# First attention of an eight-layer megakernel: the band table's copy moved on VectorE, transposes and value products in blocks of four, eight idle products

## The chip, the cores and the metric

One Trainium2 chip runs the program on all 8 of its cores, and every core executes the same instruction streams. The time is the device time in microseconds of the slowest core. TensorE (PE), VectorE (DVE), ScalarE (ACT) and GpSimd (POOL) each follow a stream of their own in program order, and SyncE (SP) issues the loads. They meet only at semaphores.

## The reference: what is computed

The whole program is four attention layers and four feed-forward layers, one after the other, on `x` of 4 x 512 x 128, with a context `ctx_1024` of 4 x 77 x 128. The change lies in the first attention, and in how a table of the fourth layer is prepared:

```
x = x + _L0_xattn_ref(_layernorm(x, axis=-1), ctx_1024, ctx_1024, Wq, bq, Wk, bk, Wv, bv, Wo, bo, mask, padding)
x = x + _L0_ffn_ref(_layernorm(x, axis=-1), gate_w, Wg, Wu, Wd)
x = x + _L1_xattn_ref(...)
x = x + _L1_ffn_ref(...)      # six local-attention layers, windows of 32
...
```

In the first attention 512 queries of a core attend to 77 keys with 16 heads of 8 features each: scores with a mask, softmax over the keys, the product with the values, an output projection with a bias, and the residual. The local attention of `_L1_ffn_ref` masks its scores with a band; the kernel keeps that band as a constant table.

## The kernel before

Each core holds `X` as 128 features x 512 tokens in SBUF for the whole run. The work of a layer is written as one function per engine (`l0x_tensor`, `l0x_scalar`, `l0x_vector`, `l0x_pool` for the first attention), and the order on each engine is that of the calls. Nothing reorders it.

The first attention works on four tiles `t` of 128 queries. For each tile:

- PE computes the scores of the 16 heads in three PSUM banks (L267 the scores, L268 the mask added through a product with the identity). Part 0 is the first 12 heads in two banks, part 1 the last 4 heads. Banks are reused, so parts of later tiles wait on `l0_sub`.
- DVE takes the negated maxima (L378, L380) and subtracts them while it copies the scores to SBUF (L382, L384): that is `l0x_shift`. ACT takes the exponentials (L333). DVE adds them up and inverts the sums (L389, L391): `l0x_sums`. POOL multiplies by the inverse, 8 heads at a time (L444); for the last 8 heads of the last tile DVE does it (L418).
- PE transposes the probabilities of four heads at a time (`l0x_turn`, L279, four transposes into one PSUM bank, group `m` of 4). Groups alternate between two banks, and a group waits until the group two before it has been copied out. ACT copies a bank to SBUF (`l0x_turned`, L337); the last two groups of the last tile go to banks 0 and 1 and are copied by DVE (L421).
- PE multiplies with the values (`l0x_pv`, L290, four products of 32 output rows each). ACT copies the context of two tiles (`l0x_context`, L342), PE projects it (`l0x_out`, L297), DVE adds bias and residual (L425). After the second half the layer norm of the next layer starts (L117, `ln2_tensor`).

The order on PE before the change is one loop over the 16 groups, a transpose group and, two groups behind it, a value product group:

```python
for i in range(4 * NT + 2):
    if i < 4 * NT:
        l0x_turn(pe, i // 4, i % 4)
    ...
    if i >= 2:
        l0x_pv(pe, (i - 2) // 4, (i - 2) % 4)
```

Between the last value products and the second projection, PE computes keys and values of the third layer (`l1x_keys_tensor`, L656, L658), and ACT copies those (L664, L667) ahead of the second context.

DVE, after the query projection is copied (L404), does the early work of two later layers: `l1x_early_vector` (L712 to L717) and `l1f_early_vector` (L1122, L1123). The second waits for the loads of the rotary table and of the band table, the last of the constants on SP's queue, zeroes a column and casts the band table from float32 to bfloat16:

```python
def l1f_early_vector(dve):
    dve.wait_ge(l1_const, 16 * 2)
    dve.memset(before(0), 0.0).then_inc(p_y, 1)
    dve.tensor_copy(BANDS[:, :], BANDS32[:, :]).then_inc(p_pre, 1)
```

Only `l1f_tensor`, the fourth layer, reads that table. `keep_warm(pe, n, bank)` issues `n` products of 128x128 with 128 columns whose result nobody reads (L161).

Of the kernel before, what the change touches and what calls it, by code (L numbers as in the profile page):

```python
# [60 lines left out]
def build(nc, a, out):  # L61

    with ExitStack() as ctx:
# [3 lines left out]
        def sem(name):  # L67
            return ctx.enter_context(nc.semaphore(name))
# [88 lines left out]
        def keep_warm(pe, n, bank=0):  # L157


            for _ in range(n):  # L160
                pe.matmul(PS[:, bank, 0:P], CENTER, CENTER, start=True, stop=True)  # L161
# [32 lines left out]
        def ln2_pool(pool, k, n=T):  # L194
# [37 lines left out]
        HB = 6  # L232
        S_FIRST, S_LAST = [(0, 1), (3, 4), (1, 2), (3, 4)], [2, 0, 0, 1]
        X_TURN, X_PV, X_WO = [5, 6], [7, 2], [3, 4]
        (l0_set, l0_proj, l0_k, l0_kb, l0_v, l0_q, l0_mask, l0_score, l0_max, l0_sub, l0_exp, l0_rc, l0_nrm, l0_turn, l0_pt,
         l0_pv, l0_cx, l0_wo) = [sem("l0_" + n) for n in "set proj k kb v q mask score max sub exp rc nrm turn pt pv cx wo".split()]

        def first_scores(t):
            b0, b1 = S_FIRST[t]
# [13 lines left out]

        def l0x_score(pe, t, part):
            if t == 1:
                pe.wait_ge(l0_k, 1)
                pe.wait_ge(l0_v, 1)
            if (t, part) == (1, 1):
                pe.wait_ge(l0_sub, 1)
            elif t == 2:  # L260
                pe.wait_ge(l0_sub, (2, 4)[part])
            elif t == 3:
                pe.wait_ge(l0_sub, (3, 5)[part])
            for n in range(*((0, 2), (2, 3))[part]):
                h0, h1 = HB * n, min(HB * n + HB, H0)
                o = PS[:, (*S_FIRST[t], S_LAST[t])[n], 0:(h1 - h0) * S2]
                pe.matmul(o, XM_Q[:, t * P:(t + 1) * P], XM_KB[:, h0:h1, :], start=True, stop=False)  # L267
                mm = pe.matmul(o, IDB[:, :], over(XM_MQ[:, t, :], h1 - h0), start=False, stop=True)  # L268
            mm.then_inc(l0_score, 1)

        def l0x_turn(pe, t, m):
            if t == NT - 1 and m >= 2:
                pe.wait_ge(l0_rc, 3 * NT + 1)
            else:
                pe.wait_ge(l0_nrm, 2 * t + m // 2 + 1)
                if 4 * t + m >= 2:
                    pe.wait_ge(l0_pt, 4 * t + m - 1)
            for s in range(4):
                mm = pe.transpose(PS[0:S2, turn_bank(t, m), s * P:(s + 1) * P], XM_L[t][:, 4 * m + s, :], IDF[:, :])  # L279
            mm.then_inc(l0_turn, 1)  # L280
# [18 lines left out]
        def l0x_tensor(pe):  # L299
            ln2_tensor_center(pe, LN_L0X, X)  # L300
            pe.wait_ge(l0_loaded, 16 * 6)
            pe.matmul(PS[:, 3, 0:S2], L0W[:, 1, :], CT[:, :], start=True, stop=True).then_inc(l0_proj, 1)
            pe.matmul(PS[0:S2, 4, 0:P], CT[:, :], L0W[:, 2, :], start=True, stop=False)
            pe.matmul(PS[0:S2, 4, 0:P], ONEROW[0:1, 0:S2], BVROW[:, :], start=False, stop=True).then_inc(l0_proj, 1)
            ln2_tensor_var(pe, LN_L0X)
            pe.wait_ge(const_loaded, 16)
            ln2_tensor_out(pe, LN_L0X)
            pe.matmul(PS[:, 5, :], L0W[:, 0, :], xn, start=True, stop=True).then_inc(l0_proj, 1)

            pe.wait_ge(pool_const, 3)  # L310
            pe.wait_ge(l0_mask, 2)
            pe.wait_ge(l0_kb, 1)
            pe.wait_ge(l0_q, 1)
            for t in range(3):
                l0x_score(pe, t, 0)
                l0x_score(pe, t, 1)
            l0x_score(pe, 3, 0)
            for i in range(4 * NT + 2):
                if i < 4 * NT:
                    l0x_turn(pe, i // 4, i % 4)  # L320
                if i == 2:
                    l0x_score(pe, 3, 1)
                if i >= 2:
                    l0x_pv(pe, (i - 2) // 4, (i - 2) % 4)
                if i == 11:
                    l0x_out(pe, 0)
            l1x_keys_tensor(pe)
            l0x_out(pe, 1)

        def l0x_exp(act, t, part):  # L330
            act.wait_ge(l0_sub, 2 * t + part + 1)
# [12 lines left out]
        def l0x_scalar(act):  # L344
            ln2_scalar(act, LN_L0X)
            act.wait_ge(l0_proj, 1)
            act.activation(XM_K, PS[:, 3, 0:S2], ACT.Identity, bias=L0B[:, 1:2]).then_inc(l0_k, 1)
            act.wait_ge(l0_proj, 2)
            act.wait_ge(l0_set, 1)
            for m in range(4):  # L350
                at = m * (QW + DK0)
                ins = act.activation(XM_VB_HEADS[0:S2, :, at:at + DK0], PS[0:S2, 4, 0:P].rearrange("p (s f) -> p s f", s=NQ)[
                    :, :, m * DK0:(m + 1) * DK0], ACT.Copy)
            ins.then_inc(l0_v, 1)
            l1x_weights_scalar(act)
            for t in range(2):
                l0x_exp(act, t, 0)
                l0x_exp(act, t, 1)
            for t in range(2):
                l0x_turned(act, t, 0)  # L360
                l0x_turned(act, t, 1)
                l0x_exp(act, t + 2, 0)
                l0x_turned(act, t, 2)
                l0x_turned(act, t, 3)
                l0x_exp(act, t + 2, 1)
            for m in range(4):
                l0x_turned(act, 2, m)
                if m == 1:
                    l0x_context(act, 0)
            l0x_turned(act, 3, 0)  # L370
            l0x_turned(act, 3, 1)
            l1x_keys_scalar(act)
            l0x_context(act, 1)
# [19 lines left out]
        def l0x_vector(dve):  # L393
# [9 lines left out]
            dve.wait_ge(l0_proj, 3)  # L403
            dve.tensor_scalar(XM_Q, PS[:, 5, :], L0B[:, 0:1], DK0 ** -0.5, ALU.add, ALU.mult).then_inc(l0_q, 1)  # L404
            l1x_early_vector(dve)
            l1f_early_vector(dve)
            l0x_shift(dve, 0)
            l0x_shift(dve, 1)
            l0x_sums(dve, 0)
# [1 line left out]
            l0x_sums(dve, 1)  # L411
            l0x_shift(dve, 3)
            l1x_weights_vector(dve)
            l0x_sums(dve, 2)
            l0x_sums(dve, 3)
            t = NT - 1
# [12 lines left out]
        def l0x_pool(pool):  # L429
            pool.memset(XM_VB, 0.0).then_inc(l0_set, 1)  # L430
            pool.wait_ge(pool_const, 3)
            ln2_pool(pool, LN_L0X)
            pool.wait_ge(l0_loaded, 16 * 6)
            pool.wait_ge(l0_k, 1)
            pool.tensor_tensor(XM_KB.rearrange("p (m s) k -> p m s k", s=NQ),
                               XM_K.rearrange("p (m s k) -> p m s k", m=1, s=1).to_broadcast([P, 4, NQ, S2]),
                               HMASK[:, :].rearrange("p (s m o) -> p m s o", s=NQ, o=1).to_broadcast([P, 4, NQ, S2]), ALU.mult).then_inc(l0_kb, 1)
            l1x_early_pool(pool)
            for i in range(2 * NT - 1):
                t, r = i // 2, slice(8 * (i % 2), 8 * (i % 2) + 8)  # L440
                if i % 2 == 0:
                    pool.wait_ge(l0_rc, 3 * t + 3)
                x = XM_L[t][:, r, :]
                pool.tensor_tensor(x, x, along(XM_RS[:, t, r], S2), ALU.mult).then_inc(l0_nrm, 1)  # L444
# [1635 lines left out]
```

## Time and profile before

| | us |
|---|---|
| median of 3 runs | 900.78 |
| lowest, highest | 898.74, 902.63 |
| the profiled execution | 901.31 |
| its span on the slowest core (core 6) | 899.5 |
| spans of all 8 cores | 888.4 to 899.5 |
| PE busy, share of the span | 89% |
| DVE, ACT, POOL busy | 66%, 56%, 43% |

The page's busy shares are averages over eight layers with different limits; the change touches about 40 us of the 900. The page is of one execution on the slowest core. Of a timeline row the first number is the start in microseconds from the start of the span, the second the duration; x is the number of instructions merged into it, and the bracket is the engine's idle time before it with what ended it. A product of float32 counts twice in x, as it runs in two passes. "PEclk" is the granted clock of TensorE as a share of 2.4 GHz, so that 0.50 is 1.2 GHz.

### The profile page before, as it was taken

What the parts mean: (1) busy time and instruction counts of PE and PEld (TensorE: products, weight loads), DVE (VectorE), ACT (ScalarE), POOL (GpSimd) and SP (SyncE); (2) the same over time, 40 slices, a digit from 0 to 9 for tenths busy, and PEclk for the clock granted to TensorE, in tenths of its full rate; (3) what the DMA queues carried; (4) which work ended last, traced back from release to release, by engine and by line L of the source; (5) the groups of instructions that cost most, each with busy time, mean ns of one, the idle gap of its engine ahead of it and who ended that gap; (6) DMA issues with size and microseconds to landing.
All of it is one profiled execution on the core that took longest, in us unless ns stands there. A gap on an engine that the chain in (4) does not pass through costs nothing.

```text
span 899.5 us, 18319 instructions; the slowest of 8 cores (888.4 to 899.5 us)
## 1 busy us (share of the span) xinstructions
PE 800.6 (89%) x7165; PEld 515.1 (57%) x7174; DVE 592.1 (66%) x1176; ACT 507.8 (56%) x911; POOL 387.2 (43%) x480
## 2 busy tenths in 40 slices
PE   7689987799989899999899898999768999988998
PEld 5364373356556555656565665556647644653487
DVE  1738765588878878787888788787512244347544
ACT  1426413477777777777777777777521352126552
POOL 3225414665757566665657575666306000000000
PEclk9879999799999999999999999999876699999999
DMA  7400000121113112210311221111106000500000
GB/s 214 140 1 1 0 2 0 36 71 54 25 49 83 54 48 55 77 55 25 107 55 25 57 75 54 49 49 37 42 1 207 1 0 1 186 2 2 1 0 7
DMA packets 20976, 43.78 MB, mean 49 GB/s; under 512 B 7613, under 2 KB 10780, under 8 KB 19996
## 3 DMA queue, kind: packets, MB, share of 16 engines
q1 hardware_dynamic: 20892, 42.62, 16.4%
q8 instruction: 57, 0.93, 0.4%
q14 instruction: 27, 0.22, 0.1%
HBM read 31.47 MB, written 0.13 MB: 35 GB/s over the span
## 4 chain that ended last, share of the span: by engine, by line
PE 51%; DVE 23%; issue 9%; ACT 7%; POOL 6%; DMA 2%; SPq 1%; DVEq 0%; POOLq 0%; ACTq 0%
PE PS L972 7%; DVE ARENA L1147 6%; PE PS L161 5%; PE PS L1431 5%; PE PS L1426 5%; PE PS L952 5%; POOL ARENA L1224 2%; PE PS L1008 2%; DVE ARENA L1150 2%; PE PS L935 2%; PE PS L1009 2%; POOL ARENA L1217 2%; DMA BANDS<-c_bands 2%; PE PS L981 2%; PE PS L129 2%
## 5 line engine op out<-in xcount | busy, mean ns | idle before, releaser
L1217 POOL TENSOR_TENSOR ARENA<-ARENA 128x256 f32<-128x256 f32 x192 | 135.5, 730 | 87.6 <-DVE ARENA L1147 87.5
L972 PE MATMUL PS<-WQKV,Y 128*128 128x512 f32 x288 | 152.2, 630 | 11.1 <-DVE ARENA L1147 6.4
L145 POOL TENSOR_TENSOR LN_R<-LN_S,NHALF 128x2 f32<-128x2 f32 (+1 forms) x32 | 22.1, 698 | 283.1 <-DVE LN_S L140 283.0
L1147 DVE TENSOR_TENSOR ARENA<-PS,ARENA 128x1024 f32<-128x1024 f32 x96 | 117.1, 1220 | 9.6 <-ACT ARENA L1065 9.2
L1205 POOL TENSOR_TENSOR ARENA<-ARENA 128x384 f32<-128x384 f32 x96 | 78.5, 829 | 58.3 <-DVE ARENA L1110 58.3
L1224 POOL TENSOR_TENSOR ARENA<-ARENA 128x512 f32<-128x512 f32 x96 | 98.6, 1053 | 1.9 <-ACT ARENA L1058 0.6
L1065 ACT ACTIVATE ARENA<-PS 128x512 f32<-128x512 f32 x96 | 57.3, 597 | 61.4 <-PE PS L972 61.4
L972 PEld LDWEIGHTS PS<-WQKV,Y 128*128 128x128 f32 x288 | 47.2, 191 | 50.6 <-issue 22.5
L981 PE MATMUL PS<-IDF,ARENA 128*128 128x128 f32 x384 | 59.3, 288 | 12.2 <-ACT ARENA L1079 8.1
L1028 ACT ACTIVATE ARENA<-PS 128x512 f32<-128x512 f32 x96 | 57.6, 600 | 22.2 <-PE PS L935 22.2
L1108 DVE TENSOR_REDUCE ARENA<-ARENA 128x4 f32<-128x384 f32 x96 | 52.1, 543 | 20.8 <-ACT ARENA L1023 20.6
L1150 DVE TENSOR_REDUCE ARENA<-ARENA 128x8 f32<-128x512 f32 x96 | 64.9, 676 | 0.0
L1101 DVE TENSOR_REDUCE ARENA<-PS 128x4 f32<-128x384 f32 x96 | 51.9, 540 | 15.4 <-PE PS L925 14.2
L1105 DVE TENSOR_TENSOR ARENA<-PS,ARENA 128x384 f32<-128x384 f32 x96 | 53.6, 558 | 10.4 <-DVE ARENA L1101 0.9
L161 PE MATMUL PS<-LN_W 128*128 128x128 f32 x396 | 59.5, 306 | 0.0
L161 PEld LDWEIGHTS PS<-LN_W 128*128 128x128 f32 x396 | 56.1, 220 | 1.5 <-issue 0.4
L935 PE MATMUL PS<-IDF,ARENA 64*128 64x64 f32 x768 | 45.0, 237 | 13.5 <-ACT ARENA L1028 12.9
L981 PEld LDWEIGHTS PS<-IDF,ARENA 128*128 128x128 f32 x384 | 42.8, 144 | 23.9 <-POOL ARENA L1224 17.9
L952 PEld LDWEIGHTS PS<-ARENA,MOEW 128*64 128x64 f32 x1536 | 50.0, 143 | 10.9 <-ACT ARENA L1028 9.2
L935 PEld LDWEIGHTS PS<-IDF,ARENA 64*128 64x128 f32 x768 | 32.1, 139 | 41.9 <-issue 25.5
L952 PE MATMUL PS<-ARENA,MOEW 128*64 128x64 f32 x1536 | 55.1, 230 | 0.7 <-ACT ARENA L1028 0.7
L1079 ACT ACTIVATE ARENA<-PS 128x512 f32<-128x512 f32 x96 | 52.0, 594 | 3.9 <-PE PS L981 3.9
(337 smaller groups left out, 1538.1 us busy)
## 6 DMA issues: line engine op xcount, KB each, us to landing
WQKV<-L1F_qkv SPq DMA_DIRECT2D x12, 768.0 KB, 5.1
MOEW<-MOEW SPq DMA_DIRECT2D x36, 256.0 KB, 3.4
MOEW<-L2F_w SPq DMA_DIRECT2D x2, 2048.0 KB, 12.3
MOEW<-L3F_w SPq DMA_DIRECT2D x2, 2048.0 KB, 13.2
WO<-L1F_wo SPq DMA_DIRECT2D x6, 512.0 KB
W<-L1F_w SPq DMA_DIRECT2D x6, 341.0 KB
MOEW<-MOEW SPq DMA_DIRECT2D x12, 128.0 KB, 3.2
MOEW<-L0F_g SPq DMA_DIRECT2D x1, 1024.0 KB, 7.5
```

What stands on the lines that cost most here:

```text
L161: pe.matmul(PS[:, bank, 0:P], CENTER, CENTER, start=True, stop=True)
L935: mm = pe.transpose(PS[:, PT_BANK + r, sub(c, QS)], L_P[n][half(r), c // NTS, c % NTS, :], IDF[half(r), half(r)])
L952: mm = pe.matmul(PS[half(v), PV_BANK + n, j * TS + t * P + r * QS:j * TS + t * P + (r + 1) * QS], values, L_PK[2 * n + j][:, r, v, t, :], ...
L972: pe.matmul(PS[:, proj_bank(p), :], tokens(i % NS)[:, t * P:(t + 1) * P], W_QKV[:, g, q, :], start=True, stop=True).then_inc(p_proj, 1)
L981: mm = pe.transpose(PS[:, proj_bank(j), h * P:(h + 1) * P], L_QK[j][:, h * P:(h + 1) * P], IDF[:, :])
L1028: act.activation(L_PK[n].rearrange("p r v t n -> p r (v t n)"), PS[:, PT_BANK:PT_BANK + 2, 0:2 * NTS * QS], ACT.Copy).then_inc(p_pte, 1)
L1065: act.activation(L_SQ[p % 2], PS[:, proj_bank(p), :], ACT.Square).then_inc(p_sq, 1)
L1147: dve.tensor_tensor(L_T12[p % 2].rearrange("p k (h d) -> p k h d", h=8), raw, both, ALU.mult).then_inc(p_t12, 1)
L1150: dve.tensor_reduce(L_SS[:, 8 * p:8 * p + 8], L_SQ[p % 2].rearrange("p (h d) -> p h d", h=8), AX, ALU.add).then_inc(p_ss, 1)
L1205: pool.tensor_tensor(seen(n), seen(n), by_query(L_RS[n]), ALU.mult).then_inc(p_nrm, 1)
L1217: ins = pool.tensor_tensor(qk[:, :, v, :], t1[:, :, v, :], t2[:, :, 1 - v, :], ALU.add)
L1224: pool.tensor_tensor(qk, qk, along(L_RN[:, 8 * p:8 * p + 8], DH), ALU.mult).then_inc(p_qk, 1)
```

## The change

Four edits, all in the first attention:

1. On DVE, `l1f_early_vector` is called behind the fourth `l0x_shift` and `l1x_weights_vector`, ahead of the third `l0x_sums`. It stood before the first `l0x_shift`.
2. On PE, the transposes of a tile are four groups in a row, then the value products of the tile before, four groups in a row. On ACT, the first context's copy stands after the four copies of the third tile instead of after two of them.
3. On PE, `keep_warm` with 3 products stands before the second projection, and with 5 products after it. Both write bank 5.
4. The semaphores `l0_k` and `l0_v` become one, `l0_kv`.

```diff
-                pe.wait_ge(l0_k, 1)
-                pe.wait_ge(l0_v, 1)
+                pe.wait_ge(l0_kv, 2)
...
-            for i in range(4 * NT + 2):
-                if i < 4 * NT:
-                    l0x_turn(pe, i // 4, i % 4)
-                if i == 2:
+            for t in range(NT + 1):
+                if t < NT:
+                    for m in range(4):
+                        l0x_turn(pe, t, m)
+                if t == 0:
                     l0x_score(pe, 3, 1)
-                if i >= 2:
-                    l0x_pv(pe, (i - 2) // 4, (i - 2) % 4)
-                if i == 11:
+                else:
+                    for m in range(4):
+                        l0x_pv(pe, t - 1, m)
+                if t == NT - 1:
                     l0x_out(pe, 0)
             l1x_keys_tensor(pe)
+            keep_warm(pe, 3, bank=5)
             l0x_out(pe, 1)
+            keep_warm(pe, 5, bank=5)
...
             for m in range(4):
                 l0x_turned(act, 2, m)
-                if m == 1:
-                    l0x_context(act, 0)
+            l0x_context(act, 0)
...
             l1x_early_vector(dve)
-            l1f_early_vector(dve)
             l0x_shift(dve, 0)
...
             l0x_shift(dve, 3)
             l1x_weights_vector(dve)
+            l1f_early_vector(dve)
             l0x_sums(dve, 2)
```

On DVE, from the early work of the third layer to the first tile's shift; before:

```order
L717 TENSOR_TENSOR ARENA<-IOTA,ARENA 128x308 x2
L1122 MEMSET Y 64x1 [waits l1_const]
L1123 CAST BANDS<-BANDS 128x384
L378 TENSOR_REDUCE ARENA<-PS 128x12 [waits l0_score]
L380 TENSOR_REDUCE ARENA<-PS 128x4 [waits l0_score]
```

and in the changed kernel the same place and the end of the fourth tile's shift (line numbers of the changed kernel are up to three higher):

```order
L719 TENSOR_TENSOR ARENA<-IOTA,ARENA 128x308 x2
L380 TENSOR_REDUCE ARENA<-PS 128x12 [waits l0_score]
L382 TENSOR_REDUCE ARENA<-PS 128x4 [waits l0_score]
...
L727 TENSOR_SCALAR ARENA<-ARENA 128x2 [waits a_vec]
L1124 MEMSET Y 64x1 [waits l1_const]
L1125 CAST BANDS<-BANDS 128x384
L391 TENSOR_REDUCE ARENA<-ARENA 128x12 [waits l0_exp]
```

The wait for the loads now stands behind all eight maxima of the layer, in front of the third tile's sums.

On PE, the end of the layer's transposes and value products; before:

```order
L279 MATMUL PS<-IDF,ARENA 77x128 [waits l0_rc]
L279 MATMUL PS<-IDF,ARENA 77x128 x3
L290 MATMUL PS<-ARENA 32x128 [waits l0_pt]
L290 MATMUL PS<-ARENA 32x128 x3
L290 MATMUL PS<-ARENA 32x128 [waits l0_rc]
L290 MATMUL PS<-ARENA 32x128 x3
...
L658 MATMUL PS<-L1W,CT 77x128 x2
L297 MATMUL PS<-ARENA,L0W 128x256 [waits l0_sub,l0_cx]
L117 MATMUL PS<-X,LN_W 128x256 [waits ln_out,a_kv,x_done]
```

and changed:

```order
L278 MATMUL PS<-IDF,ARENA 77x128 [waits l0_rc]
L278 MATMUL PS<-IDF,ARENA 77x128 x3
L289 MATMUL PS<-ARENA 32x128 [waits l0_sub,l0_pt]
L289 MATMUL PS<-ARENA 32x128 x3
...
L296 MATMUL PS<-ARENA,L0W 128x256 [waits l0_sub,l0_cx]
...
L660 MATMUL PS<-L1W,CT 77x128 x2
L161 MATMUL PS<-LN_W 128x128 x3
L296 MATMUL PS<-ARENA,L0W 128x256 [waits l0_sub,l0_cx]
L161 MATMUL PS<-LN_W 128x128 x5
L117 MATMUL PS<-X,LN_W 128x256 [waits ln_out,a_kv,x_done]
```

The third tile's value products now all stand behind the fourth tile's transposes, the first projection behind them, and the idle products stand on both sides of the second projection.

## Rows read from the trace of the kernel before

**Rows 1.** The page, section 4: the chain that ended last, by line
```profile
PE PS L972 7%; DVE ARENA L1147 6%; PE PS L161 5%; PE PS L1431 5%; PE PS L1426 5%; PE PS L952 5%; POOL ARENA L1224 2%; PE PS L1008 2%; DVE ARENA L1150 2%; PE PS L935 2%; PE PS L1009 2%; POOL ARENA L1217 2%; DMA BANDS<-c_bands 2%; PE PS L981 2%; PE PS L129 2%
```

**Rows 2.** The chain in order of time, core 6: start, duration, what
```profile
11.04 15.33 DMA BANDS<-c_bands
...
26.51 0.36 DVE BANDS L1123
...
42.45 1.41 DVE ARENA L389 x2
...
44.21 1.23 POOL ARENA L444
```

**Rows 3.** Timeline of core 6, 17 to 32 us: DVE and PE around the wait
```profile
17.74 1.25 DVE L717 TENSOR_TENSOR ARENA<-IOTA,ARENA 128x308 f32<-128x308 f32 x3
...
22.10 0.36 PE L268 MATMUL PS<-ARENA,IDB 128*128 128x462 bf16 x1
...
26.42 0.06 DVE L1122 MEMSET Y<- 64x1 f32 x1 [7.43 <-DMA BANDS<-c_bands]
...
29.46 1.36 PE L267 MATMUL PS<-ARENA 128*128 128x308 f32 x2 [7.00 <-DVE ARENA L382]
...
31.12 0.48 DVE L380 TENSOR_REDUCE ARENA<-PS 128x4 f32<-128x308 f32 x1 [0.40 <-PE PS L268]
```

**Rows 4.** Timeline of core 6: transposes (L279), value products (L290), copies (L337)
```profile
36.59 1.03 PE L279 MATMUL PS<-IDF,ARENA 128*77 128x128 f32 x8
...
43.51 1.13 ACT L337 ACTIVATE ARENA<-PS 77x512 f32<-77x512 f32 x2
...
45.48 0.66 PE L279 MATMUL PS<-IDF,ARENA 128*77 128x128 f32 x4 [1.11 <-POOL ARENA L444]
...
46.43 0.66 PE L279 MATMUL PS<-IDF,ARENA 128*77 128x128 f32 x4
...
47.02 0.43 PE L290 MATMUL PS<-ARENA 77*32 77x128 f32 x8
...
53.19 0.64 PE L290 MATMUL PS<-ARENA 77*32 77x128 f32 x16
```

**Rows 5.** Timeline of core 6, 54 to 68 us: end of the layer, next layer norm
```profile
54.90 0.60 PE L658 MATMUL PS<-L1W,CT 128*77 128x128 f32 x4
...
56.67 0.84 PE L297 MATMUL PS<-ARENA,L0W 128*128 128x256 f32 x2 [1.16 <-ACT ARENA L342]
...
58.08 2.08 PE L117 MATMUL PS<-X,LN_W 128*128 128x256 f32 x4 [0.58 <-DVE X L425]
...
59.95 1.06 PE L161 MATMUL PS<-LN_W 128*128 128x128 f32 x4
...
67.49 0.96 PE L507 MATMUL PS<-GW,XN 128*128 128x8 f32 x8
```

**Rows 6.** Windows, core 6: stretch, length, busy of PE, PEld, DVE, ACT, POOL, PEclk, DMA
```profile
58.00:67.00 9.00, 8.92 (x38) 8.56 (x39) 2.35 (x13) 1.31 (x4) 1.77 (x3) 0.50 0.00 1
```

**Rows 7.** L1122, window and second L425: core 3 first, then core 0
```profile
26.02 0.06 DVE L1122 MEMSET Y<- 64x1 f32 x1 [7.39 <-DMA BANDS<-c_bands]
...
46.00:52.50 6.50, 6.50 (x45) 4.14 (x42) 0.85 (x1) 2.54 (x5) 1.93 (x2) 0.50 0.01 3
...
60.19 0.48 DVE L425 SCALAR_TENSOR_TENSOR X<-PS,L0B,X 128x256 f32<-128x256 f32 x1 [3.23 <-PE PS L297]
...
25.94 0.06 DVE L1122 MEMSET Y<- 64x1 f32 x1 [6.93 <-DMA BANDS<-c_bands]
...
46.00:52.50 6.50, 6.50 (x80) 4.25 (x78) 1.41 (x2) 3.53 (x7) 1.85 (x2) 1.00 0.01 3
...
56.96 0.48 DVE L425 SCALAR_TENSOR_TENSOR X<-PS,L0B,X 128x256 f32<-128x256 f32 x1 [3.07 <-PE PS L297]
```

**Rows 8.** Timeline of core 7: the same layer norm, first product and first product behind it
```profile
59.18 1.13 PE L117 MATMUL PS<-X,LN_W 128*128 128x256 f32 x4 [0.58 <-DVE X L425]
...
64.38 0.96 PE L507 MATMUL PS<-GW,XN 128*128 128x8 f32 x8
```

More of the change, by code:

```diff
@@ L234, in build @@
         X_TURN, X_PV, X_WO = [5, 6], [7, 2], [3, 4]
-        (l0_set, l0_proj, l0_k, l0_kb, l0_v, l0_q, l0_mask, l0_score, l0_max, l0_sub, l0_exp, l0_rc, l0_nrm, l0_turn, l0_pt,
-         l0_pv, l0_cx, l0_wo) = [sem("l0_" + n) for n in "set proj k kb v q mask score max sub exp rc nrm turn pt pv cx wo".split()]
+        (l0_set, l0_proj, l0_kv, l0_kb, l0_q, l0_mask, l0_score, l0_max, l0_sub, l0_exp, l0_rc, l0_nrm, l0_turn, l0_pt,
+         l0_pv, l0_cx, l0_wo) = [sem("l0_" + n) for n in "set proj kv kb q mask score max sub exp rc nrm turn pt pv cx wo".split()]
         def first_scores(t):
@@ L346, in l0x_scalar @@
             act.wait_ge(l0_proj, 1)
-            act.activation(XM_K, PS[:, 3, 0:S2], ACT.Identity, bias=L0B[:, 1:2]).then_inc(l0_k, 1)
+            act.activation(XM_K, PS[:, 3, 0:S2], ACT.Identity, bias=L0B[:, 1:2]).then_inc(l0_kv, 1)
             act.wait_ge(l0_proj, 2)
@@ L353, in l0x_scalar @@
                     :, :, m * DK0:(m + 1) * DK0], ACT.Copy)
-            ins.then_inc(l0_v, 1)
+            ins.then_inc(l0_kv, 1)
             l1x_weights_scalar(act)
@@ L433, in l0x_pool @@
             pool.wait_ge(l0_loaded, 16 * 6)
-            pool.wait_ge(l0_k, 1)
+            pool.wait_ge(l0_kv, 1)
             pool.tensor_tensor(XM_KB.rearrange("p (m s) k -> p m s k", s=NQ),
```

## The prediction

> **What bounds the kernel now.** The page first: PE is busy for 89% of the span, but its section on the chain shows a transfer among the fifteen costliest lines, the load of the band table, with 2% of 900 us [rows 1]. A load on the chain means that an engine stood still for it. The chain in order of time shows where: from 11.04 us on it is that load for 15.33 us, then DVE's copy of the table, then DVE's maxima, subtractions and sums without a break until 43.9 us, then POOL's multiplication at 44.21 and PE from 45.48 on [rows 2, 4]. So DVE's start of the softmax work sets the first attention, and its rate up to there; PE sets it behind.
>
> The timeline of the stretch gives the size. DVE ends its early work at 18.99 (17.74 + 1.25) and then waits 7.43 us for the table. The scores that it needs next have long been there: PE's last product of that stretch starts at 22.10, and PE then stands still for 7.00 us, because the next scores wait for DVE's first subtraction [rows 3]. Nobody in this layer needs the table; it is an in-order queue that holds the maxima back.
>
> Behind 45.48, a transpose group and a value group share each period: the transposes start at 46.43, the value products at 47.02, which is 0.59 later. The period is 0.95 us (45.48 to 46.43) [rows 4]. Two transpose groups in a row took 1.03 together, so that the second adds 1.03 - 0.66 = 0.37; two value groups in a row took 0.64 where one takes 0.43, so that the second adds 0.21 [rows 4]. Alternating thus costs 0.95 - 0.37 - 0.21 = 0.37 us in each period.
>
> Last, the end. PE ends the keys of the third layer at 55.50, waits 1.16 us for the context, projects, waits 0.58 for the residual, and starts the next layer norm at 58.08 [rows 5]. From 58 to 67 the granted clock is 0.50, which is 1.2 GHz [rows 6]. That layer norm takes 9.41 us to its first product behind (58.08 to 67.49). On core 7 the same instructions take 5.20 us (59.18 to 64.38), the first product 1.13 us instead of 2.08 [rows 5, 8]. The difference of 4.2 us is the clock.
>
> **The change part by part.**
>
> *The copy.* DVE's queue loses a wait of 7.43 and gets the zeroing and the copy (0.06 + 0.36, 0.45 us with their starts) back in front of the third tile's sums, where the table has been there since 26.4 us, some 8 us earlier. From the copy to the third tile's sums DVE now needs 42.45 - 26.42 = 16.03 us, copy included. Two waits change. The 0.40 before L380 at 31.12 goes, since PE then no longer starts late and slow. A new one comes: the second tile's maxima need scores that PE ends at 22.46 (22.10 + 0.36) [rows 3], and DVE is there about 0.6 us earlier (18.99 plus one tile's shift, an estimate of 2.8 us from 16.03 less sums and copy). Sum: -7.43 - 0.40 + 0.6 = **-7.2 us** at POOL's multiplication at 44.21. What is late next is that multiplication and then PE. The exponentials, the sums and POOL's multiplications all hang on DVE and move with it. No DMA is moved on any queue; the weights of the next layer were issued ahead of the table.
>
> *The blocks.* What counts lies behind the third tile's first multiplication. Before, PE needs 8.98 us there: eight periods of 0.95 (7.6), the first projection (0.4) and the last value products, up to the keys' first products, some 0.5 us ahead of those at 54.90 [rows 5]. Now: four transpose groups of the third tile, paced by ACT's copies, of which two took 1.13 [rows 4], so 0.55 each: about 2.5 with the first one's 0.66; value products 0.66 + 0.4 for the drains on both sides; four groups of the fourth tile at 0.37 to 0.5: 1.8; value products 1.05; projection 0.6; value products 0.85. Together 7.9 against 8.98, so **-1.1**; the bounds are -3.0 (eight times 0.37, nothing else in the way) and +0.5 (every group waits for its copy, 0.66 + 0.55 = 1.2 instead of 0.95, for the four groups of the third tile, less half the drains). I take -1.0, near the middle, because with two banks the copies overlap the transposes.
> On this, the Trainium skill says in "TensorEngine Tiling (Array Packing)", under "PSUM Bottleneck", that once tiling has sped up TensorE the copies out of PSUM may be the limit, and that both ScalarE and VectorE should take them. Here ACT alone copies the first fourteen groups. If that rule held throughout, transposes would go at 0.55 and not at 0.37, and the term would be some 1.4 us smaller than the -3.0 bound; the trace of before cannot tell, as its period of 0.95 is above both.
>
> *The gap that the blocks leave.* Before, PE waits 1.11 us for the third tile's multiplication [rows 4]. In blocks the second tile's transposes and the first tile's value products end earlier, while the multiplication still comes at DVE's pace: by the rates above the gap grows to about 2 us. It costs nothing in itself. But on core 3 the clock went to 1.2 GHz at this place, behind that same wait of 1.1 us, and stayed there for the whole stretch from 46 to 52.5, in which core 0 was at full clock. Core 3's second residual starts at 60.19, core 0's at 56.96 [rows 7]; their waits for the table had ended within 0.1 us of each other, at 26.02 and 25.94, so the price is 60.19 - 56.96 = 3.2. With a longer gap I expect it on most cores. **+3.0**, between 0 and 4.2 (the layer norm's price for 9 us at that clock).
>
> *The idle products.* Three before the second projection: two took 1.06 at 1.2 GHz [rows 5], so at full clock three take at most 0.8. PE waited 1.16 there; they are covered. Without that cover (low clock, 1.6 us) they cost 0.4. Five behind it take at most 1.3 at full clock, while projection, residual and their gaps took 58.08 - 56.67 = 1.41 at a falling clock, of which PE is free after 0.5: they end about **0.3 us** after the layer norm could start, and 1.5 after it at 1.2 GHz. What they are to do is fill: before, PE stood still for 1.16 and 0.58 and the clock then fell. Now 0.4 of the first is left and none of the second, so I expect the layer norm at full clock: **-4.2**. Bounds: 0 (still slow) and -4.2.
>
> *The semaphore.* ACT increments it twice in the order in which both waiters want it: nothing.
>
> **Sum.** -7.2 - 1.0 + 3.0 + 0.3 - 4.2 = -9.1 against the profiled execution's own 901.31 (span 899.5): 892.2. That execution is 0.5 above the median of the three runs, and the time is that of the slowest of eight cores, which gets the worse of the clock terms: I forecast **892.4 us**. (From no change, a measurement of this kernel can tell about 0.5%, 4.5 us: faster is below 896.3.)
>
> **Rivals.**
>
> A. *Full clock everywhere.* The gap in the middle does not lower the clock. Then 901.3 - 12.1 = 889.2. For it: seven of eight cores kept the clock through the old gap. Against: the gap is longer, and one core of eight with a drop is enough, if it is a slow one.
>
> B. *The idle products do not hold the clock.* The drop in the middle happens and the layer norm still runs at 1.2 GHz, on the slowest core: -7.2 - 1.0 + 3.0 + 1.5 = -3.7 to -5, so about 897. For it: on core 3 the clock fell twice, in the middle and again at the layer norm.
>
> C. *Another wait takes the place of the table's.* If DVE stands for the scores and exponentials instead, only part of the 7.43 comes back: say half, 896. Against: but for four heads, the scores of two tiles are ready by 22.5.
>
> D. *Slower than before: the bank handshake.* In a block each group must wait for the copy of the group two before it. If the handshake serialised fully (transposes 0.66, copy 0.55 and no overlap), sixteen groups would take 19.4 us instead of 15.2 in periods of 0.95, and the value blocks 0.85 to 1.05 each on top, 3.8: +8.0 against -7.2, with both clock prices (+3.0, +1.5) about 906. It decides from a distance of some 1.2 us between groups of a block. Against: two groups in a row took 1.03 [rows 4], with copies side by side.
>
> E. *The late layers.* The spans of the eight cores lie 11 us apart with the same program (888.4 to 899.5, in the table of times), of which this layer's clock explains 3 to 7: the rest comes later on, where each core stands otherwise to the clock. A shift of 9 us deals these anew. On the slowest of eight it should mostly cancel, but it can move the result by 3 to 5 us either way: 887 to 889 where it helps.
>
> That the change doesn't do what it says is no case here: the order on DVE shows the wait behind the maxima, and its load is 7 us early.
>
> **Chances.** The forecast (890.5 to 894.5) 0.46; A 0.17; B 0.15; C 0.05; D 0.02; E on the good side 0.07, on the bad side (895 to 899) 0.08. The range reaches from E's better end over A to B: 888.0 to 897.0; left out are D, C's worse half and E's tails. Faster by over 0.5%: forecast, A, E's good side, half of B, of C and of E's bad side, and some of their edges: 0.87. Same 0.11, slower 0.02.
>
> **What would show it.** In the profile of the changed kernel the first L380 on DVE starts at 19.0 us with no wait for the bands, and L1124 near 35 without idle time before it; the first multiplication of the third tile starts near 37.0; transposes in a block follow at 0.4 to 0.6 us and value groups at 0.21; PE idles about 2 us before the third tile's transposes and the windows behind it show 0.50 on most cores; the layer norm starts near 53 and takes about 5.2 us at 1.00. I am wrong in the first term if DVE idles elsewhere for over 2 us before 35; in the second if groups in a block are over 0.7 us apart; in the third if the clock stays at 1.00 from 38 to 50; in the last if the layer norm takes over 7 us.

## The result, and the profile after

| | before | changed |
|---|---|---|
| median of 4 runs, us | 901.70 | 889.63 |
| lowest, highest | 898.74, 904.73 | 887.47, 892.42 |
| ratio (95% interval) | | 0.9868 (0.9823 to 0.9913) |
| span of core 6, the slowest, in the profiled execution | 899.5 | 887.0 |
| spans of all cores | 888.4 to 899.5 | 873.7 to 887.0 |

The changed kernel is 12 us faster; 892.4 had been forecast, with a range of 888 to 897. The same kernel, run again beside others, gave 886.70 and a ratio of 0.9843 (0.9805 to 0.9881). Some runs of any of these kernels fall into a slower state, in which the cores of a die show a lower clock; the medians and ratios here and below leave them out.

The page's section on the chain by line, in the changed kernel:

```profile
PE PS L974 7%; DVE ARENA L1149 6%; PE PS L161 5%; PE PS L1433 5%; PE PS L1428 5%; PE PS L954 4%; POOL ARENA L1226 2%; PE PS L1010 2%; PE PS L937 2%; DVE ARENA L1152 2%; PE PS L1011 2%; PE PS L129 2%; PE PS L983 2%; POOL ARENA L1219 2%; PE PS L1676 2%
```

The load of the band table, there in [rows 1], is gone from it. The timeline of core 6 through the layer (its line numbers differ by one to three from those before):

```profile
18.38 1.12 DVE L380 TENSOR_REDUCE ARENA<-PS 128x12 f32<-128x924 f32 x1 [0.90 <-PE PS L267]
...
27.23 1.10 PE L278 MATMUL PS<-IDF,ARENA 128*77 128x128 f32 x8 [0.18 <-POOL ARENA L446]
...
28.67 1.12 PE L278 MATMUL PS<-IDF,ARENA 128*77 128x128 f32 x8 [0.34 <-ACT ARENA L340]
...
33.62 0.06 DVE L1124 MEMSET Y<- 64x1 f32 x1
33.71 0.36 DVE L1125 CAST BANDS<-BANDS 128x384 bf16<-128x384 f32 x1
...
35.84 4.12 POOL L446 TENSOR_TENSOR ARENA<-ARENA 128x616 f32<-128x616 f32 x3 [3.10 <-DVE ARENA L393]
...
37.11 3.62 PE L278 MATMUL PS<-IDF,ARENA 128*77 128x128 f32 x16 [1.92 <-POOL ARENA L446]
...
41.67 1.97 PE L278 MATMUL PS<-IDF,ARENA 128*77 128x128 f32 x16
...
48.49 0.70 PE L296 MATMUL PS<-ARENA,L0W 128*128 128x256 f32 x2 [0.49 <-ACT ARENA L345]
...
49.03 1.28 PE L161 MATMUL PS<-LN_W 128*128 128x128 f32 x10
49.23 0.48 DVE L427 SCALAR_TENSOR_TENSOR X<-PS,L0B,X 128x256 f32<-128x256 f32 x1 [3.43 <-PE PS L296]
...
50.15 1.03 PE L117 MATMUL PS<-X,LN_W 128*128 128x256 f32 x4
...
55.24 0.96 PE L509 MATMUL PS<-GW,XN 128*128 128x8 f32 x8
```

DVE has no idle time before L1124: the table was there. In its place stands a wait of 0.90 us before the first maxima, for the first scores. Against [rows 3]: 7.43 us of waiting have become 0.90. The trace of the kernel before held that wait already, hidden behind the longer one. Its core 6 ended the first tile's scores at 19.86, which is 0.87 behind the end of DVE's early work at 18.99:

```profile
19.49 0.37 PE L268 MATMUL PS<-ARENA,IDB 128*128 128x462 bf16 x1
```

PE's wait before the third tile's transposes has grown from 1.11 [rows 4] to 1.92. The layer norm takes 5.09 us (50.15 to 55.24), where it took 9.41 [rows 5].

The windows of core 6 (length, busy of PE, PEld, DVE, ACT, POOL, then the granted clock, DMA):

```profile
37.00:40.20 3.20, 3.09 (x14) 2.73 (x15) 1.81 (x3) 1.22 (x3) 2.96 (x3) 0.50 0.00 0
41.00:60.00 19.00, 18.51 (x196) 14.91 (x189) 7.59 (x29) 7.25 (x17) 2.35 (x4) 1.00 0.01 2
```

Behind the gap of 1.92 us the clock is 0.50, which is 1.2 GHz, and from 41 on it is full through the layer norm, where [rows 6] had 0.50.

**Where core 6's time went.** Five marks cut the stretch: the query copy on DVE (L404, now L406), POOL's first multiplication of the third tile, the start of the second residual, the start of the layer norm, and the first product behind it. From the starts of these rows:

| stretch, core 6 | before | changed | difference | foreseen |
|---|---|---|---|---|
| start to query copy | 16.76 | 15.25 | -1.5 | 0 |
| query copy to the multiplication | 27.45 | 20.59 | -6.9 | -7.2 |
| multiplication to second residual | 13.33 | 13.39 | +0.1 | -1.0 + 3.0 |
| residual to layer norm | 0.54 | 0.92 | +0.4 | +0.3 |
| layer norm | 9.41 | 5.09 | -4.3 | -4.2 |
| experts of the next layer | 48.79 | 49.01 | +0.2 | 0 |

The remaining 0.5 of the span's 12.5 lies in the later layers.

The first two rows belong together. In the kernel before, the multiplication starts at 43.0 to 45.6 us on all cores, although the query copy starts anywhere from 13.0 to 16.8: every core had to wait for a table that came at 25.2 to 27.7. In the changed kernel it follows the query copy, 20.6 to 22.1 behind it, and starts at 33.3 to 37.3. An early query copy, worth nothing before, now counts. So the move gains 8.4 us at this mark on core 6 (44.21 to 35.84), and 9.5 in the mean of the eight cores (8.6 in the repeat); part of that is the scatter of the query copy, which started earlier in these executions.

The later layers did not change their part. From the layer norm behind the next layer's experts to the end of the program a core takes 773 to 783 us before, 772 to 783 changed and 772 to 780 in the repeat. Single runs of one kernel lie up to 9 us apart too.

### The profile page after: what moved, and what is told of

Read it like the earlier page. It is cut to its first block, busy times and chain, and to the rows that moved or that the text cites. A ratio compares the mean times of both kernels' runs of the same rounds, so it can differ in the third digit from the quotient of the medians.

```text
span 887.0 us, 18359 instructions; the slowest of 8 cores (873.7 to 887.0 us)
## 1 busy us (share of the span) xinstructions
PE 796.4 (90%) x7190; PEld 514.1 (58%) x7190; DVE 592.3 (67%) x1176; ACT 507.1 (57%) x911; POOL 386.5 (44%) x480
## 3 DMA queue, kind: packets, MB, share of 16 engines
q1 hardware_dynamic: 20892, 42.62, 16.8%
## 4 chain that ended last, share of the span: by engine, by line
PE 56%; DVE 20%; issue 9%; ACT 7%; POOL 6%; DMA 0%; DVEq 0%; POOLq 0%; SPq 0%; ACTq 0%
PE PS L974 7%; DVE ARENA L1149 6%; PE PS L161 5%; PE PS L1433 5%; PE PS L1428 5%; PE PS L954 4%; POOL ARENA L1226 2%; PE PS L1010 2%; PE PS L937 2%; DVE ARENA L1152 2%; PE PS L1011 2%; PE PS L129 2%; PE PS L983 2%; POOL ARENA L1219 2%; PE PS L1676 2%
## 5 line engine op out<-in xcount | busy, mean ns | idle before, releaser
L1110 DVE TENSOR_REDUCE ARENA<-ARENA 128x4 f32<-128x384 f32 x96 | 52.2, 543 | 20.5 <-ACT ARENA L1025 20.2
L1103 DVE TENSOR_REDUCE ARENA<-PS 128x4 f32<-128x384 f32 x96 | 51.9, 540 | 12.5 <-PE PS L927 11.2
L937 PE MATMUL PS<-IDF,ARENA 64*128 64x64 f32 x768 | 44.8, 236 | 13.4 <-ACT ARENA L1030 12.9
L983 PEld LDWEIGHTS PS<-IDF,ARENA 128*128 128x128 f32 x384 | 42.4, 144 | 23.3 <-POOL ARENA L1226 17.3
```

What stands on the lines that cost most here:

```text
L937: mm = pe.transpose(PS[:, PT_BANK + r, sub(c, QS)], L_P[n][half(r), c // NTS, c % NTS, :], IDF[half(r), half(r)])
L983: mm = pe.transpose(PS[:, proj_bank(j), h * P:(h + 1) * P], L_QK[j][:, h * P:(h + 1) * P], IDF[:, :])
```

## The experiments

The same marks, read from the timelines of all eight cores, in every kernel that ran (us; where cores differ, the number of cores in parentheses). "Gap" is PE's wait before the third tile's transposes.

| kernel | copy to multiplication | gap | to second residual | to layer norm | layer norm |
|---|---|---|---|---|---|
| before | 26.6 to 31.5 | 0.5 to 1.1 | 13.2 to 13.7 (7), 16.4 | 0.54 | 5.2 to 9.5 |
| changed | 20.6 to 22.1 | 1.9 | 12.3 (2), 13.3 to 13.9 (6) | 0.91 | 5.1 |
| changed, again | 20.6 to 21.6 | 1.9 | 12.3, 13.3 to 13.5 (5), 15.4 (2) | 0.91 | 5.1 |
| move alone | 20.6 to 21.9 | 1.6 | 16.2 to 20.7 | 0.54 | 6.8 to 9.6 |
| blocks alone | 27.1 to 32.2 | 1.4 to 1.8 | 12.3 (6), 13.9, 14.4 | 0.54 | 5.2 to 9.0 |
| idle products alone | 27.9 to 34.6 | 0.6 to 1.1 | 13.2 | 0.91 | 5.1 |
| changed without idle products | 20.6 to 21.4 | 1.9 | 12.3, 13.4 to 13.5 (5), 15.3 (2) | 0.54 | 5.2 to 8.3 |
| changed without blocks | 20.6 to 22.1 | 1.6 | 13.2 (2), 16.2 to 19.7 (6) | 0.91 | 5.1 |
| changed, gap filled | 20.6 to 23.2 | 0.2 | 12.3 | 0.91 | 5.1 |
| gap filled, copy late | 20.1 to 21.3 | 0 | 12.5 | 0.91 | 5.1 |

Each row is of one execution. The experiments were measured in three groups, each beside the kernel before, so across groups the ratios are what can be compared.

The theory is this: the table's wait is worth 7 us; the idle products give the layer norm its full clock; the blocks save 1 us that the longer gap's low clock takes back. The rival is that the idle products only cost, and that the denser layer or the blocks bring the clock.

The fourth edit, the merged semaphore, has no experiment of its own. The move alone, which keeps the two semaphores, takes the same 20.6 us from the query copy to the multiplication as the changed kernel, so the merge is worth nothing in that stretch.

### The moved copy alone

```diff
             l1x_early_vector(dve)
-            l1f_early_vector(dve)
...
             l1x_weights_vector(dve)
+            l1f_early_vector(dve)
             l0x_sums(dve, 2)
```

> The kernel before with the table copy moved alone. My theory: from the query copy to POOL's first multiplication of the third tile 20.6 us instead of 27.4, on every core; from there to the second residual 13.3 as before; the next layer norm still 8 to 9.4 us on most cores, at 1.2 GHz, since PE stands still before and after the second projection as before. The time 6 to 8 us under before, ratio 0.992. The rival, that an earlier and denser layer alone brings the full clock to the layer norm, expects 5.1 us there on at least six cores and a ratio near 0.987.

Measured: 897.92, ratio 0.9940 (0.9921 to 0.9960). The first stretch is as expected. The layer norm took 8.3 to 9.6 us on four cores and 6.8 on the other four, not 8 to 9.4 on most; on none did it take the 5.1 that the rival expected on at least six. The stretch to the second residual was not foreseen: all eight cores fell to 1.2 GHz behind a gap of 1.6 us. Timeline and window of core 1 of this kernel:

```profile
37.12 4.12 POOL L444 TENSOR_TENSOR ARENA<-ARENA 128x616 f32<-128x616 f32 x3 [3.10 <-DVE ARENA L391]
...
38.39 0.66 PE L279 MATMUL PS<-IDF,ARENA 128*77 128x128 f32 x4 [1.62 <-POOL ARENA L444]
...
57.35 0.48 DVE L425 SCALAR_TENSOR_TENSOR X<-PS,L0B,X 128x256 f32<-128x256 f32 x1 [4.67 <-PE PS L297]
...
57.89 2.08 PE L117 MATMUL PS<-X,LN_W 128*128 128x256 f32 x4 [0.58 <-DVE X L425]
...
66.91 0.96 PE L507 MATMUL PS<-GW,XN 128*128 128x8 f32 x8
```

```profile
39.10:66.20 27.10, 25.36 (x155) 18.16 (x156) 5.44 (x17) 6.33 (x15) 3.90 (x5) 0.50 0.00 1
```

PE is busy for 25.4 of 27.1 us and the clock stays at 0.50 all the while: 20.2 us to the residual instead of 13.2, and 9.0 for the layer norm. A core like this gives back 7 us of what the move had won.

### The blocks alone

```diff
-            for i in range(4 * NT + 2):
-                if i < 4 * NT:
-                    l0x_turn(pe, i // 4, i % 4)
...
+            for t in range(NT + 1):
+                if t < NT:
+                    for m in range(4):
+                        l0x_turn(pe, t, m)
```

(the whole of the second edit, with ACT's first context behind the third tile's copies)

> The kernel before with the blocks of transposes and value products alone. My theory: 12.3 us from POOL's multiplication of the third tile to the second residual on a core that keeps the clock, 13.4 to 13.9 on one that falls to 1.2 GHz behind the gap of 1.9 us, which most do; so the time is within 1 us of before, ratio 0.999 to 1.001. The rival, that blocks are worth 0.37 us in each of the periods, expects 10.5 to 11.5 us and 2 to 3 us less. A second rival, that the blocks bring the full clock to the layer norm, expects 5.1 us there and 4 us less.

Measured: 898.95, ratio 0.9953 (0.9927 to 0.9978), so more than expected. Core 1 of this kernel:

```profile
44.73 4.12 POOL L445 TENSOR_TENSOR ARENA<-ARENA 128x616 f32<-128x616 f32 x3 [2.59 <-DVE ARENA L392]
...
45.99 1.10 PE L279 MATMUL PS<-IDF,ARENA 128*77 128x128 f32 x8 [1.41 <-POOL ARENA L445]
...
57.05 0.48 DVE L426 SCALAR_TENSOR_TENSOR X<-PS,L0B,X 128x256 f32<-128x256 f32 x1 [3.43 <-PE PS L297]
```

From 44.73 to 57.05 are 12.32 us, against 13.2 in turns: the blocks are worth 0.9 at full clock, not 2 to 3. Nor do they bring the layer norm's clock by themselves: it took 5.2 us on four cores here and 6.7 to 9.0 on the other four. Before, one core of eight had 5.2. Whether the blocks have a share in that difference, these single executions cannot tell. Two cores fell to low clock behind the gap and took 13.9 and 14.4, where a core in turns took 16.4 [rows 7]. The interval's near end is a gain of 2 us, still over twice the 0.9. The shorter low stretch on the cores that fall and the faster layer norm on three more cores may be part of it; how much stays open.

### The idle products alone

```diff
             l1x_keys_tensor(pe)
+            keep_warm(pe, 3, bank=5)
             l0x_out(pe, 1)
+            keep_warm(pe, 5, bank=5)
```

> The kernel before with the eight idle products alone. My theory: the layer norm starts 0.4 us later behind the residual and takes 5.1 us instead of 9.4 at full clock on nearly all cores; the table wait stays; the time 3 to 4 us under before, ratio 0.996. The rival, that the idle products only cost, expects the layer norm at 8 to 9.4 us on most cores and a time 0.4 us above before.

Measured: 896.82, ratio 0.9922 (0.9892 to 0.9952), which is 7 us less, where 3 to 4 were expected. Core 6 of this kernel, timeline and window:

```profile
59.68 0.70 PE L297 MATMUL PS<-ARENA,L0W 128*128 128x256 f32 x2 [0.49 <-ACT ARENA L344]
...
60.42 0.48 DVE L427 SCALAR_TENSOR_TENSOR X<-PS,L0B,X 128x256 f32<-128x256 f32 x1 [3.03 <-PE PS L297]
...
61.33 1.03 PE L117 MATMUL PS<-X,LN_W 128*128 128x256 f32 x4
...
66.43 0.96 PE L509 MATMUL PS<-GW,XN 128*128 128x8 f32 x8
```

```profile
57.00:66.00 9.00, 8.45 (x71) 7.79 (x72) 3.04 (x14) 2.29 (x8) 1.74 (x3) 1.00 0.01 3
```

The wait before the projection is 0.49 instead of 1.16 [rows 5], the clock stays at 1.00, and the layer norm takes 5.10 us on all eight cores. The idle products alone do that, with the table's wait still in place. By the marks they save 3.9 us on a core like core 6 and 2.7 in the mean of the eight cores. The interval starts at 4.3, so these marks do not account for all of the gain, and the rest stays open.

### The changed kernel without its idle products

```diff
-            keep_warm(pe, 3, bank=5)
             l0x_out(pe, 1)
-            keep_warm(pe, 5, bank=5)
```

> The changed kernel without its eight idle products. My theory: the layer norm is back at 8 to 9.4 us on most cores, at 1.2 GHz, all else as changed, and the time 3 to 4 us above the changed kernel (893 where that has 889.6). The rival, that the blocks or the earlier arrival brought the clock, expects it at 5.1 us and the time 0.4 us below the changed kernel.

Measured: 893.22, ratio 0.9869 (0.9820 to 0.9919). The layer norm took 8.25 us on four cores, 6.8 on two and 5.2 on two. Core 2 of this kernel:

```profile
49.15 0.70 PE L296 MATMUL PS<-ARENA,L0W 128*128 128x256 f32 x2 [1.17 <-ACT ARENA L343]
50.42 1.32 PE L117 MATMUL PS<-X,LN_W 128*128 128x256 f32 x4 [0.58 <-DVE X L425]
...
58.67 0.96 PE L507 MATMUL PS<-GW,XN 128*128 128x8 f32 x8
```

With the idle products it is 5.1 us on all cores of every kernel that has all eight, and without them it is not, with or without the move and the blocks. That settles what brings the clock; the times alone, with intervals of 1%, would not have.

### The changed kernel without its blocks

```diff
-            for t in range(NT + 1):
...
+            for i in range(4 * NT + 2):
```

(PE and ACT in the order of before)

> The changed kernel with its transposes and value products back in turns: the moved copy and the idle products without the blocks. My theory after the first runs: the gap before the third tile's transposes is 1.6 us and the clock falls behind it on all or nearly all cores; in turns it stays at 1.2 GHz for 7 us or more, so 16 to 20 us from POOL's multiplication to the second residual against 12.3 to 13.9 with blocks; layer norm 5.1 us on most cores. The time 3 to 5 us above the changed kernel, ratio to before 0.991 to 0.992. The rival, that the blocks are worth only the 0.9 us that they save at full clock, expects at most 14.8 us there and 1 us above the changed kernel.

Measured: 891.74, ratio 0.9893 (0.9861 to 0.9924), 5.0 above the changed kernel beside it (886.70, ratio 0.9843); the two intervals overlap a little. Six of eight cores fell, core 1 for 17 us:

```profile
52.63 1.14 PE L657 MATMUL PS<-CT,L1W 128*128 128x77 f32 x4
...
55.79 1.22 PE L296 MATMUL PS<-ARENA,L0W 128*128 128x256 f32 x2
56.80 1.41 PE L161 MATMUL PS<-LN_W 128*128 128x128 f32 x10
```

```profile
40.10:57.00 16.90, 16.90 (x117) 11.28 (x116) 2.10 (x4) 4.43 (x10) 1.41 (x1) 0.50 0.00 1
```

PE never idles in that window, and the clock comes back only at 57.0, behind the third layer's keys (from 52.63) and the second projection (55.79). In blocks, in the timeline of core 6 under the result, the low stretch ends after 3.4 us. So beside the moved copy the blocks are worth 4 to 6 us on the slowest core (19.7 against 13.9, and 15.5 in the repeat) and not 0.9: they shorten the low stretch. Why it ends sooner in blocks, no run here shows.

### The changed kernel again

> The changed kernel once more, beside the others on one chip. Two readings are open: the granted clock of 0.81 in the next layer's experts (65 to 81 us on one die), with 1.8 us longer there. If all cores' full clock at the layer norm brings it on, it is there again on at least one die and the experts take 49.0 to 50.6 us; if it was an accident of that execution, they take 48.8 on all cores. And the start: the query copy at 12.6 to 16.7 us varies from execution to execution and not with the kernel. Ratio 0.987 again.

Measured: 886.70, ratio 0.9843 (0.9805 to 0.9881). The experts of the next layer took 48.8 us on all cores. In the first execution they had taken 50.6 on cores 0 to 3; this window is of core 0 there:

```profile
66.00:80.00 14.00, 14.00 (x28) 5.98 (x27) 13.35 (x30) 5.88 (x11) 6.34 (x5) 0.81 0.00 0
```

0.81 is neither of the two levels. It did not come back in this stretch in the repeat or in any other kernel, so the change does not bring it with it each time. The query copy starts between 13.2 and 16.8 us here, between 12.6 and 17.3 in the other kernels with and without the moved copy. So the 1.5 us in the table of core 6 are the scatter of that start, although only the moved copy lets an early start count.

### The gap filled

```diff
                 if t < NT:
+                    if t == 2:
+                        pe.wait_ge(l0_pt, 7)
+                        keep_warm(pe, 7, bank=5)
                     for m in range(4):
                         l0x_turn(pe, t, m)
```

> The changed kernel with seven idle products more, in the gap of 1.9 us before the third tile's transposes. If the fall to 1.2 GHz on six of eight cores comes from that gap and costs 1.0 to 1.6 us, this has no low stretch between 34 and 44 us, 12.3 us from POOL's multiplication to the second residual on all cores, and 1 us less in time. If the fall comes from the transposes in blocks themselves, the low stretch stays and the time is the same or 0.2 us longer.

Measured: 888.13, ratio 0.9833 (0.9795 to 0.9872), against 886.70 and 0.9843 for the changed kernel beside it. The times can't tell the two apart, but the marks can. Core 1, timeline and window:

```profile
36.69 1.83 PE L161 MATMUL PS<-LN_W 128*128 128x128 f32 x14
37.42 4.12 POOL L449 TENSOR_TENSOR ARENA<-ARENA 128x616 f32<-128x616 f32 x3 [3.10 <-DVE ARENA L396]
38.69 1.10 PE L278 MATMUL PS<-IDF,ARENA 128*77 128x128 f32 x8 [0.17 <-POOL ARENA L449]
```

```profile
37.00:40.50 3.50, 2.99 (x26) 2.60 (x24) 3.36 (x6) 1.23 (x3) 3.08 (x3) 1.00 0.00 0
```

No core has a low stretch between 34 and 44 us, and all eight take 12.3 us. The transposes in blocks do not lower the clock by themselves; with the gap gone it holds.

### The gap filled and the copy later still

```diff
             l1x_weights_vector(dve)
-            l1f_early_vector(dve)
             l0x_sums(dve, 2)
...
             dve.tensor_tensor(XM_L[t][:, 8:H0, :], ...).then_inc(l0_rc, 1)
+            l1f_early_vector(dve)
```

> As the one with seven idle products more, and the table's zeroing and copy behind DVE's last multiplication, ahead of its copies of the last transposes, where it idles for 4.4 us in the changed kernel. The copy's 0.36 to 0.45 us then leave the path: 20.2 us from the query copy to POOL's multiplication of the third tile instead of 20.6, and 1.4 us less than the changed kernel in all. If DVE is needed there after all, the second residual comes up to 0.4 later instead and nothing is gained. Ratio to before 0.985.

Measured: 886.62, ratio 0.9828 (0.9793 to 0.9863). Core 3:

```profile
37.65 0.06 DVE L1127 MEMSET Y<- 64x1 f32 x1
37.74 1.14 DVE L1128 CAST BANDS<-BANDS 128x384 bf16<-128x384 f32 x1
```

The first stretch fell from 20.6 to 20.1. The cast takes 1.14 us there instead of 0.36, beside POOL's multiplications, and the second residual came 0.13 later on every core. Net that gains 0.4 us. In all it is 1.4 to 2.0 on the cores of the changed kernel that had a low stretch, where 1.4 was expected. The ratio is the lowest of all, but the interval overlaps the changed kernel's.

### Which idle products hold the clock

Three kernels from the last one, with only the three products ahead of the second projection, only the five behind it, and three on either side:

```diff
-            keep_warm(pe, 5, bank=5)
```

> The kernel with the filled gap and the late copy, with only the three idle products ahead of the second projection. If those three hold the clock, the layer norm takes 5.1 us on all cores and starts 0.54 us behind the residual's start instead of 0.91: 0.4 us less. If the five behind the projection do, the layer norm runs at 1.2 GHz for part of it on two cores or more, at 6.7 to 9.4 us.

```diff
-            keep_warm(pe, 3, bank=5)
```

> The same with only the five idle products behind the second projection. PE then idles 1.16 us before that projection. If that stretch is what lets the clock fall, some cores have the layer norm at over 6 us; if the 0.58 behind the projection is, all cores have 5.1. From residual to layer norm 0.91 us either way.

```diff
-            keep_warm(pe, 5, bank=5)
+            keep_warm(pe, 3, bank=5)
```

> The same with three idle products on either side. They end about 0.66 us behind the projection's issue, so the layer norm starts 0.54 to 0.6 us behind the residual's start, 0.35 less than with five, and the clock holds: 5.1 us on all cores. The time equals the kernel with the filled gap and the late copy less 0.3 us, which the measurement can't tell; ratio to before 0.983.

Measured: 888.94 and 885.20 in single runs, and 886.22 with a ratio of 0.9852 (0.9820 to 0.9884). With the three ahead alone, the layer norm starts 0.54 us behind the residual's start and takes 5.20 us on all eight cores. Core 3 of that kernel:

```profile
48.08 0.70 PE L296 MATMUL PS<-ARENA,L0W 128*128 128x256 f32 x2 [0.49 <-ACT ARENA L347]
...
48.81 0.48 DVE L429 SCALAR_TENSOR_TENSOR X<-PS,L0B,X 128x256 f32<-128x256 f32 x1 [3.43 <-PE PS L296]
49.35 1.13 PE L117 MATMUL PS<-X,LN_W 128*128 128x256 f32 x4 [0.58 <-DVE X L429]
```

With the five behind alone, two cores fell to 1.2 GHz. Core 3, timeline and window:

```profile
47.39 1.17 PE L296 MATMUL PS<-ARENA,L0W 128*128 128x256 f32 x2 [1.16 <-ACT ARENA L347]
48.36 2.34 PE L161 MATMUL PS<-LN_W 128*128 128x128 f32 x10
48.60 0.48 DVE L429 SCALAR_TENSOR_TENSOR X<-PS,L0B,X 128x256 f32<-128x256 f32 x1 [3.90 <-PE PS L296]
...
50.49 1.23 PE L117 MATMUL PS<-X,LN_W 128*128 128x256 f32 x4
```

```profile
47.60:50.80 3.20, 3.20 (x13) 3.02 (x14) 1.65 (x9) 0.00 (x0) 0.00 (x0) 0.50 0.01 3
```

The five products then take 2.34 us instead of 1.28, and the layer norm starts 1.89 us behind the residual instead of 0.91. So the wait of 1.16 us ahead of the projection is what lets the clock fall, and the three products there hold it; the wait of 0.58 behind it lowered the clock on none of the sixteen cores of the other two kernels. Beside the three ahead, the five behind cost 0.37 and give back 0.10 (5.10 instead of 5.20): 0.27 us for nothing. Three behind cost nothing and gave nothing. Without the three ahead, the five behind may be of use: the two cores that fell had the layer norm at 5.3 us, where six of eight cores without any idle products had 6.8 to 8.25. The filled gap and the late copy differ there too, so this is not shown. The times don't separate these versions: 0.3 us are below what a run can show.

## Why the prediction came out as it did

The direction and the range held, and so did the terms of the blocks and of the idle products. Two terms were mis-sized: the low clock in the middle by 2 us, and the copy by 1 to 2 us. Both errors made the forecast gain too small, so they add up and do not cancel.

- **The copy, -7.2.** Measured -6.9 from the query copy on core 6, and with the move alone 20.6 us on the cores where the query copy came late, the same as changed. The term was counted against core 6's query copy alone. Against the start of the program, which is what the time counts, the multiplication came 8.4 us earlier on core 6, 1.5 of it by an early query copy that now counts. In the mean of the eight cores it came 8.6 to 9.5 earlier, as four of them had waited longer for the table than core 6, up to 10.1 us (core 7). The new wait was foreseen at the second tile's maxima, 0.6; it came at the first tile's, 0.90, and none at the second: the 0.87 us that the trace of before shows there had been overlooked.
- **The blocks, -1.0.** At full clock 0.9 (12.3 against 13.2), in two kernels. The rule of the Trainium skill that the prediction named ("TensorEngine Tiling (Array Packing)", "PSUM Bottleneck": the copies out of PSUM may become the limit) agrees with the trace within a block: four transpose groups whose copies all go to ACT take 2.56 us (27.23 to 28.67 + 1.12, with 0.34 of waiting for ACT), the last tile's four, which use four banks and DVE's help, 1.97 us.
- **The low clock in the middle, +3.0.** This is the step that failed. That the gap would grow to about 2 us (1.92) and that most cores would fall (six of eight) held; in the repeat seven fell. But the price came from core 3 of the kernel before, where PE worked in turns; in blocks it is 1.0 to 1.6 on six cores of the changed kernel and 3.1 on two of the repeat. Had the blocks not been there, 3.0 would have been too low: the move alone cost 3.0 to 7.5. The prediction treated the blocks and the clock's price as two terms to be added; the runs show that they belong together.
- **The idle products, +0.3 and -4.2.** Measured +0.37 and -4.3, and shown by adding them alone and taking them away. The -4.2 is the price on a slow core: in the mean of the eight cores the layer norm gained 3.1 (8.2 to 5.1). That the five behind do nothing beside the three ahead was not foreseen.
- **The sum.** With 1.2 in the place of 3.0 it would have been 890.6, and with 8.4 in the place of 7.2 as well 889.4; the measured 889.6 can't tell these from each other, as the spread of runs is larger. Rival A gave 889.2, but its mechanism, full clock everywhere, is not what the changed kernel showed. Rival B was refuted on all sixteen profiled cores of the changed kernel. The handshake of rival D would have needed 1.2 us between groups; where ACT copies they stand 0.63 apart on average (2.56 less 0.66, over three). Rival E, that the later layers shift, is not seen beyond their usual scatter of 10 us.

## What to carry to other kernels

A wait for a load in an in-order queue delays everything behind it, so put what is needed late behind what is needed now, and then look at what arrives early: an engine that is brought forward can leave a gap on TensorE whose low clock costs more than the gap (1.6 us of gap cost 3 to 7.5 here). And count what a late load costs on every core, from the start of the program, because cores differ in how long they wait for it (6.6 to 10.1 us here). Here idle products did their work in the wait itself, ahead of the instruction that waits; those behind it only delayed, once the ones ahead were there. Price a low-clock stretch from a place with the same instruction pattern, since here it cost 1 us in blocks and up to 7 in turns.

## What the runs showed of the hardware that was not expected

- With transposes and value products in turns, a clock that had fallen stayed at 0.50 for 6.8 us or more: for 16.9 us with PE busy throughout (core 1 without blocks), and for 27.1 with PE busy for 94% of them (core 1 of the move alone, where the keys, the projection and the layer norm follow from 52.9 on). In blocks it came back after 3.4 us on six of eight cores, and after 6.8 on two cores of the repeat (from 39.9 to 46.7 us on one) and on two without the idle products.
- Waits of 1.1 to 1.9 us were enough for the clock to fall on some cores and not on others of the same execution, at the same instructions. With three products in the wait of 1.16 us and seven in that of 1.9, the clock was 1.00 on all eight cores.
- A granted clock of 0.81 held one die for 15 us once, in the experts, at 1.8 us of cost on cores 0 to 3, and the other die for 6.3 to 6.5 us. The Trainium skill, in "TensorE: Matmul & The Clock Gate", Part 1, describes a peak-current limit of 13/16 that takes a whole die, which is this value. The traces agree only in part: late in the same execution 0.81 stood on cores 2 and 3 (704 to 720 us) and on 6 and 7 (706 to 711) and not on the other four, and in the kernel with the blocks alone it stood, for its last 38 us, on cores 4 and 5 alone (from 859 us on). What set it off no run shows; the experts of all eleven later profiles are without it.
- A cast of 128x384 on DVE took 0.36 us where POOL stood still and 1.14 to 1.15 beside POOL's multiplications, on every core.
